# Input layer on row halves, copies shared with ScalarE, passes written out, and pairs that begin later

**Profile.** The page is one execution under the profiler, slowest core; times in us unless marked ns, Lnnn a source line. Parts: engine busy times, 40 slices in busy tenths (PEclk is TensorE's granted clock), DMA queues, the critical chain, the costliest instruction groups (busy, mean ns, idle before and its releaser), DMA issues.

```text
span 1793.9 us, 39590 instructions
## 1 busy us (share of the span) xinstructions
PE 1674.5 (93%) x14208; PEld 1448.4 (81%) x14208; DVE 1185.2 (66%) x2826; ACT 850.8 (47%) x1963; POOL 622.8 (35%) x683
## 2 busy tenths in 40 slices
PE   0789999999999999999999999999999999999996
PEld 0778888889788888978888888888978888888855
DVE  7758486684857658485775848668485765848472
ACT  3216435363544626445362653536354462645564
POOL 4234243242433424243341424324243342424121
PEclk9899999999999999999999999999999999999989
DMA  7222322334232333422333232233423233322222
GB/s 133 36 44 68 73 67 61 68 87 80 61 71 60 77 67 79 84 59 60 65 79 78 68 73 65 63 69 86 80 62 72 61 74 67 79 55 64 57 72 68
DMA packets 219802, 125.28 MB, mean 70 GB/s; under 512 B 118744, under 2 KB 217432, under 8 KB 217432
## 3 DMA queue, kind: packets, MB, share of 16 engines
q1 hardware_dynamic: 219608, 122.76, 31.5%
HBM read 23.59 MB, written 18.87 MB: 24 GB/s over the span
## 4 chain that ended last, share of the span: by engine, by line
PE 31%; issue 29%; POOL 19%; DVE 11%; ACT 4%; SPq 2%; DMA 2%; POOLq 1%; DVEq 0%; ACTq 0%
PE conv_ps L890 12%; POOL yg L431 11%; PE inv_ps L913 6%; PE dw_ps L961 4%; POOL x_lo L424 3%; PE two_ps L903 3%; DVE patches L768 3%; DVE st L583 2%; SPq L360 2%; ACT z L494 2%; PE two_ps L988 2%; POOL xt L415 2%; DMA zside<-z 2%; PE two_ps L930 1%; PE inv_ps L988 1%
## 5 line engine op out<-in xcount | busy, mean ns | idle before, releaser
L890 PE MATMUL conv_ps<-x_hi,taps_lo 128*128 128x288 f32 x1728 | 566.2, 328 | 0.0
L890 PE MATMUL conv_ps<-x_hi,taps_hi 128*128 128x288 f32 x1728 | 529.7, 307 | 21.9 <-DVE taps_lo L833 14.9
L890 PE MATMUL conv_ps<-x_lo,taps_hi 128*128 128x288 f32 x1728 | 530.0, 307 | 0.0
L431 POOL TENSOR_TENSOR yg<-yg,fft_col 80x576 f32<-80x576 f32 x256 | 293.0, 1145 | 487.1 <-ACT yg L508 487.1
L750 DVE COPY z<-inv_ps 64x288 f32<-64x288 f32 (+2 forms) x768 | 332.3, 433 | 58.1 <-PE inv_ps L943 38.2
L890 PEld LDWEIGHTS conv_ps<-x_hi,taps_hi 128*128 128x128 f32 x1728 | 328.5, 190 | 43.9 <-issue 22.9
L890 PEld LDWEIGHTS conv_ps<-x_lo,taps_hi 128*128 128x128 f32 x1728 | 328.5, 190 | 32.2 <-issue 31.4
L890 PEld LDWEIGHTS conv_ps<-x_hi,taps_lo 128*128 128x128 f32 x1728 | 328.3, 190 | 24.8 <-issue 19.1
L508 ACT ACTIVATE yg<-yg 80x576 f32<-80x576 f32 x256 | 175.2, 684 | 298.5 <-DVE yg L738 298.4
L494 ACT ACTIVATE z<-inv_ps 64x288 f32<-64x288 f32 (+2 forms) x768 | 302.6, 394 | 23.9 <-PE inv_ps L943 5.0
L424 POOL TENSOR_TENSOR x_lo<-xt,x_hi 128x288 fp32r<-128x288 f32 x192 | 154.1, 803 | 372.1 <-ACT x_hi L478 372.1
(11 more groups left out here) (109 smaller groups left out, 1736.8 us busy)
## 6 DMA issues: line engine op xcount, KB each, us to landing
zside<-z SPq DMA_DIRECT2D x768, 78.0 KB, 2.8
x<-in_x_dram SPq DMA_DIRECT2D x64, 288.0 KB, 5.9
xb<-x SPq DMA_DIRECT2D x256, 72.0 KB, 2.1
out_dram<-xb SPq DMA_DIRECT2D x64, 288.0 KB, 4.0
dw<-in_dw_taps_dram SPq DMA_DIRECT2D x4, 1024.0 KB, 15.0
wout<-in_w_out_dram SPq DMA_DIRECT2D x8, 4.0 KB, 2.0
zside<-in_c_grid_dram SPq DMA_DIRECT2D x1, 121.5 KB, 2.1
xb<-in_l_weight_dram SPq DMA_DIRECT2D x4, 12.0 KB, 1.7
```

What stands on the lines that cost most here:

```text
L431: pool.tensor_tensor(spectrum[0:NFR, m % YRING], spectrum[0:NFR, m % YRING], fft2_col[0:NFR, GC * m:GC * (m + 1)].unsqueeze(2).broadcast_t ...
L890: done = mm(conv_ps[a % CONV_BANKS][:, 0:CN], taps[:, j, dx, :], data[:, j, :, dx:dx + W], start=(i == 0), stop=(i == MACS - 1))
```

**Timings so far.**

| | before |
|---|---|
| median of 3 runs (us) | 1796.45 |
| lowest, highest (us) | 1791.68, 1802.48 |
| profiled execution, own time (us) | 1796.12 |
| its span (us) | 1793.9 |
| TensorE matmul busy (us, share) | 1674.5, 93% |
| TensorE weight loads busy | 1448.4, 81% |
| VectorE busy | 1185.2, 66% |
| ScalarE busy | 850.8, 47% |
| GpSimd busy | 622.8, 35% |
| granted TensorE clock (share of full speed) | 0.989 |
| chain that ended last | PE 31%, issue 29%, GpSimd 19%, VectorE 11% |

**Task.**

```python
x = x + conv9x9(group_norm(x), gaussian_kernels(weight)) + bias   # L0, 32 -> 32 channels
v = group_norm(x)
v = conv1x1(v, w_in) + b_in                                       # the input layer, 32 -> 64 channels
f = rfft2(patches_8x8(v)) * fft1                                  # forward
y = gelu(concat([f.real, f.imag]))
v = irfft2(complex(y) * fft2)                                     # inverse
v = gelu(depthwise7x7(v, w_dw) + b_dw)                            # dw
x = x + conv1x1(v, w_out) + b_out                                 # turn, project
```

**Change tried.**

1. The input layer is taken in 3 trips (steps 10, 13 and 16) in place of 9 units (steps 9 to 17). Each position is computed by two matmuls, on rows 0 to 63 and on rows 64 to 127, each against a weight of 128 columns, into different banks; each bank gathers three positions.
2. In the first two trips, two of the four banks are copied by ScalarE, and GpSimd adds the bias in place; the other eight banks of a pass stay with VectorE.
3. The passes are written out on SyncE, ScalarE, VectorE and GpSimd, without loops.
4. Steps are taken in pairs from 24 on (before: 20), and inverse and dw alternate within a pair; ScalarE's order follows.
5. The weights of the convolution's spread change, and with them where VectorE's additions, transforms and normalisations stand in the order.

```diff
-WIN_STEP, DFT_STEP, IDFT_STEP, DW_STEP = 9, 18, 20, 24
+WIN_TRIPS = (10, 13, 16)
+WIN_POS = PAIRS // 2
+DFT_STEP, IDFT_STEP, DW_STEP = 18, 20, 24
...
-CONV_WEIGHT = [20 if n == 0 else 3 if n < DFT_STEP else 16 if n < IDFT_STEP else 14 if n < DW_STEP
+CONV_WEIGHT = [20 if n == 0 else 5 if n < 10 else 6 if n < DFT_STEP else 16 if n < IDFT_STEP else 14 if n < DW_STEP
                else 10 if n < DFT_STEP + GROUPS else 12 for n in range(STEPS)]
...
 def taken(n, conv):
-    if not conv or n < IDFT_STEP:
+    if not conv or n < DW_STEP:
         return (n,)
     return () if n % 2 else (n, n + 1)
+def settled(n):
+    return n if n < DW_STEP else n | 1
...
-        win = sb("win", [P, C2, BANDS])
+        win = sb("win", [P, C2, 2])
...
-        NWIN = BR * PAIRS // 2
+        NWIN = 4 * len(WIN_TRIPS)
+        LENT = [(r, bank) for r in range(len(WIN_TRIPS) - 1) for bank in (1, 3)]
...
+        def win_bank(r, bank):
+            third, h = divmod(bank, 2)
+            at = PAIRS * r + WIN_POS * third
+            return (patches[:, :, :].rearrange("p o (q t) -> p o q t", q=BANDS)[:, :, 2 * h:2 * h + 2, at:at + WIN_POS],
+                    win_ps[bank][:, 0:P * WIN_POS].rearrange("p (t o q) -> p o q t", t=WIN_POS, o=C2))
...
# GpSimd
+                    for r in (win_trips(n) if spectral else ()):
+                        for k, (t, bank) in enumerate(LENT):
+                            if t == r:
+                                pool.wait_ge(win_copied, len(LENT) * last + k + 1)
+                                to, _ = win_bank(r, bank)
+                                pool.tensor_tensor(to, to, win_bias(), ALU.add).then_inc(win_biased, 1)
...
-            with pool.Fori(1, B - 1) as it:
+            for it in range(1, B - 1):
                 one_pass(it, True, True, True)
...
# ScalarE
+                    for r in (win_trips(n) if spectral else ()):
+                        for bank in (b for t, b in LENT if t == r):
+                            act.wait_ge(win_done, NWIN * last + 4 * r + bank + 1)
+                            to, product = win_bank(r, bank)
+                            nc.scalar.activation(to, product, ACT.Copy).then_inc(win_copied, 1)
...
                     if len(steps) == 2:
                         gelu_spectrum(last, n - DFT_STEP)
-                        odd_to_z(last, n - IDFT_STEP)
-                        odd_to_z(last, n + 1 - IDFT_STEP)
-                        gelu_pixels(last, n - DW_STEP)
-                        gelu_pixels(last, n + 1 - DW_STEP)
+                        for step in steps:
+                            odd_to_z(last, step - IDFT_STEP)
+                            gelu_pixels(last, step - DW_STEP)
                         gelu_spectrum(last, n + 1 - DFT_STEP)
...
# VectorE
-                    for w in (win_units(n) if spectral else ()):
-                        dve.wait_ge(win_done, NWIN * last + w + 1)
-                        v.tensor_tensor(patches[:, :, :].rearrange("p o (q t) -> p o q t", q=BANDS)[:, :, :, 2 * w:2 * w + 2],
-                                        win_ps[w % 4][:, :].rearrange("p (t o q) -> p o q t", t=2, o=C2),
-                                        bin_row[:, :].unsqueeze(2).unsqueeze(3).broadcast_to([P, C2, BANDS, 2]), ALU.add).then_inc(win_ready, 1)
+                    for r in (win_trips(n) if spectral else ()):
+                        for bank in range(4):
+                            if (r, bank) not in LENT:
+                                dve.wait_ge(win_done, NWIN * last + 4 * r + bank + 1)
+                                to, product = win_bank(r, bank)
+                                v.tensor_tensor(to, product, win_bias(), ALU.add).then_inc(win_ready, 1)
...
# TensorE
                     if m == 0:
-                        pe.wait_ge(win_ready, NWIN * (last + 1))
+                        pe.wait_ge(win_ready, DVE_BANKS[-1] * (last + 1))
+                        pe.wait_ge(win_biased, len(LENT) * (last + 1))
...
-                    for w in (win_units(n) if spectral else ()):
-                        r = 2 * w // PAIRS
+                    for r in (win_trips(n) if spectral else ()):
                         pe.wait_ge(xbn_ready, BR * last + r + 1)
-                        if w >= 4:
-                            pe.wait_ge(win_ready, NWIN * last + w - 3)
-                        if w == 2 and output:
+                        if r:
+                            pe.wait_ge(win_ready, DVE_BANKS[-1] * last + DVE_BANKS[r])
+                            pe.wait_ge(win_copied, len(LENT) * last + 4 * r - DVE_BANKS[r])
+                        elif output:
                             pe.wait_ge(out_ready, UNITS * last)
-                        for t in (2 * w, 2 * w + 1):
-                            j = t % PAIRS
-                            done = mm(win_ps[w % 4][:, BANDS * C2 * (t % 2):BANDS * C2 * (t % 2 + 1)],
-                                      xbn[:, r, 2 * j:2 * j + 2, :].rearrange("p a n -> p (a n)"),
-                                      win[:, :, :].rearrange("p o q -> p (o q)"), start=True, stop=True)
-                        done.then_inc(win_done, 1)
+                        for third in range(2):
+                            for t in range(WIN_POS):
+                                j = WIN_POS * third + t
+                                for h in range(2):
+                                    rows = slice(PX * h, PX * (h + 1))
+                                    done = mm(win_ps[2 * third + h][:, P * t:P * (t + 1)],
+                                              xbn[rows, r, 2 * j:2 * j + 2, :].rearrange("p a n -> p (a n)"),
+                                              win[rows].rearrange("p o q -> p (o q)"), start=True, stop=True)
+                                    if t == WIN_POS - 1:
+                                        done.then_inc(win_done, 1)
...
                     for step in steps:
                         inverse(last, step)
-                    for step in steps:
                         depthwise(last, step)
```

More of the change, by code:

```diff
@@ L90, in taken @@
 def taken(n, conv):
-    if not conv or n < IDFT_STEP:
+    if not conv or n < DW_STEP:
         return (n,)
     return () if n % 2 else (n, n + 1)
+def settled(n):
+    return n if n < DW_STEP else n | 1
 FINISH = {a: n for n in range(STEPS) for a in finished(n)}
+NORMAL = {a: settled(FINISH[a]) for a in range(ACCS) if (a + AHEAD) % PARTS == 0}
+LEAN = {a: settled(FINISH[a] + 1) for a in NORMAL}
+MIX = {a: settled(LEAN[a] + 1) for a in NORMAL}
 SPLIT = []
 for _a in range(ACCS):
-    SPLIT.append(min(STEPS - 1, max([FINISH[_a] + (1 if (_a + AHEAD) % PARTS else 3), *SPLIT[-1:]])))
+    SPLIT.append(min(STEPS - 1, max([settled(FINISH[_a] + (3 if _a in NORMAL else 1)), *SPLIT[-1:]])))
 assert PARTS * (CHUNKS - 1) - AHEAD in [a for n in range(STATS_STEP + 8) for a in finished(n)]
@@ L197, in build @@
         xbn_ready = sem("xbn_ready")
-        win_done, win_ready = sem("win_done"), sem("win_ready")
+        win_done, win_ready, win_copied, win_biased = sem("win_done"), sem("win_ready"), sem("win_copied"), sem("win_biased")
         dft_done, idft_done = sem("dft_done"), sem("idft_done")
@@ L206, in build @@
         stored = sem("stored")
-        NWIN = BR * PAIRS // 2
+        NWIN = 4 * len(WIN_TRIPS)
+        LENT = [(r, bank) for r in range(len(WIN_TRIPS) - 1) for bank in (1, 3)]
+        DVE_BANKS = [4 * r - sum(t < r for t, _ in LENT) for r in range(len(WIN_TRIPS) + 1)]
         X1_ADDS = CHUNKS * ADDS[-1]
@@ L224, in wait_xt, with win_bias, win_trips @@
                 engine.wait_ge(xt_dve, DVE_PARTS * (CHUNKS * i + s) + j - POOL_PARTS + 1)
-        def win_units(n):
-            return range(n - WIN_STEP, n - WIN_STEP + 1) if 0 <= n - WIN_STEP < NWIN else range(0)
+        def win_bank(r, bank):
[3 more added lines that the diff above has]
+                    win_ps[bank][:, 0:P * WIN_POS].rearrange("p (t o q) -> p o q t", t=WIN_POS, o=C2))
+        def win_bias():
+            return bin_row[:, :].unsqueeze(2).unsqueeze(3).broadcast_to([P, C2, 2, WIN_POS])
+        def win_trips(n):
+            return [r for r, step in enumerate(WIN_TRIPS) if step == n]
         def halo_parts(m, c):
@@ L250, in ahead, with new_chunks @@
             return [t for a in range(ACCS) if conv and SPLIT[a] == n for t in target(it, a, prep)]
-        def new_chunks(it, n, conv, prep):
-            return [(i, t // PARTS) for a in range(ACCS) if conv and FINISH[a] == n for i, t in target(it, a, prep) if t % PARTS == 0]
+        def new_chunks(steps, it, n, conv, prep):
+            return [(i, t // PARTS) for a in steps if conv and steps[a] == n for i, t in target(it, a, prep)]
         block = ctx.enter_context(nc.Block())
@@ L375, in _ @@
             one_pass(2, 0, 1, True, True, True, True)
-            with sp.Fori(0, B // 2 - 2) as pair:
-                one_pass(2 * pair + 3, 1, pair + 2, True, True, True, True)
```

(36 more changed lines are left out.)

**Forecast.** TensorE, busy 93% of the span, was taken to set the time through its own instruction stream. The terms -32 - 17 - 5 + 11 + 10 + 3 gave -30 us, so 1766 us, range 1738 to 1790.

**Outcome.**

| | before | after |
|---|---|---|
| median of 4 runs (us) | 1795.8 | 1766.47 |
| lowest, highest | 1791.68, 1802.48 | 1765.69, 1768.02 |
| span of the profiled execution | 1793.9 | 1764.5 |
| mean granted clock | 0.989 | 0.990 |

The account below looks back on a forecast made before the run.

Parts of the forecast that it names:

- The input layer: Convolution input on TensorE: 64-row halves side by side cut it from 7.7 to 5.7 us a pass, saving 32 us in 16 passes.
- The wait of forward for the patches: Forward transform on TensorE waits 22.0 us for the last biased patches; with the last trip at step 16, 17 should go.
- The alternation: Inverse alternating with depthwise: two more changes of tile shape per pair, at some 0.05 us, cost +10 us.
- the waits behind the side transfers: TensorE's 9.3 us of waits behind side transfers and the like: alternating inverse with depthwise should save some 5 us.
- Single steps 20 to 23: Steps taken singly bring two more changes between convolution and transforms a pass, about 0.35 us each: +11 us.
- The first trip behind the last output addition: The input layer's first trip, a step earlier, may wait for the last output addition: +3 us.
- The written-out passes: Writing out the passes without loops was taken to cost or save nothing.
- The way to the other side: Doubled weight loads prevent overlap: 0.107 us a record, 8.7 us a pass (+16), added changes eat saved waits; about 1806 us.

**Why the total was right and several steps were not.**

The main cause of the measured 29 us: the input layer's matmuls on 64 rows run side by side, so that a pass needs 5.2 us of TensorE for it in place of 7.7, and the alternation of inverse and dw keeps that saving from turning into waits for GpSimd. The kernel before took 1795.8 us. Shown by four medians: the kernel before with the new layer alone took 1794.8 us, with the alternation alone 1803.6, with both 1763.5, and the changed kernel with full-row matmuls 1808.8. Neither part alone is a gain worth the name. "The new layer" here takes in the copies shared with ScalarE and GpSimd and the new spread of the convolution.

- The input layer, forecast at 5.7 us a pass and 32 us in all. The mechanism held and the size was somewhat low: 0.064 us a record (forecast 0.065), but 0.19 us a trip for the changes of tile shape and not 0.33. That is 5.2 us a pass, about 39 us in all. The Trainium skill, TensorE: Matmul & The Clock Gate, Part 3, says that matmuls on different row groups run at the same time, with starts some 4 ns apart. The trace agrees in that they overlap; the starts are 7 ns apart in the second and third trip of a pass and 35 ns in the first.
- The wait of forward for the patches, forecast to shrink by 17 of 22.0 us: it shrank by 16.0, to 6.0.
- The waits for GpSimd, not in the forecast, and its largest omission. The inverse's wait for GpSimd's weighting was 7.4 us before, 28.6 in the changed kernel, 50.3 with the alternation taken out, and 51.8 with the new layer alone, where it and a wait of the forward for VectorE's scaling (17.9 us, 1.8 before) took the gain. With the layer alone, in the last pair step of a pass, TensorE comes to the inverses 0.3 us sooner, as 19 convolution matmuls and not 21 stand ahead of them; and ScalarE, through which the group passes on its way to GpSimd, takes it up 4.2 us after its forward and not 2.9. The later ScalarE is the larger part there; what in the change moves it was not tested. The changed kernel has the same 6.2 us from that forward to its inverse, but a dw in between: its wait there is 1.1 us and not 2.0.
- The alternation, forecast as a cost of 10 us in changes of shape against 5 us saved of the waits behind the side transfers: this step failed on both sides. Two inverses and two dw take 3.11 us alternating and 3.16 in blocks, so the changes are free; and with it taken out the kernel took 1789.3 us, 23 more (16 by its fastest execution, as the granted clock was lower in the others). What it saves is the wait for GpSimd, 28.6 us and not 50.3. The wait of dw for its side transfers is longer with it, 14.8 us and not 3.8. The forecast priced it by the waits of the kernel before, where it is indeed a loss (1803.6 us with it alone), and not by the waits that the rest of the change makes.
- Single steps 20 to 23, forecast at +11 us: failed. With pairs there the kernel took 1764.8 us beside 1766.5. The forecast priced a trip more between convolution and transforms by its gaps alone; with pairs there the forward waits 16.9 us for VectorE's scaling, where it waits 1.8 with single steps.
- The first trip behind the last output addition, forecast at +3 us: it did not come. The input layer waited 0.7 us for that addition in the whole execution.
- The written-out passes, taken as nothing: right on the kernel before (1794.9 us written out, 1795.8 as it was), wrong in the changed one. With the loops back it took 1798.1 us, 32 more. The new order gives ScalarE work up to the end of a pass: 2.61 us without an instruction at the branch, and the clock at 0.66 in the 5 us behind. With the loops and the old order, the new layer and the alternation took 1763.5 us, so loops cost only where that order is. The Trainium skill, Runtime: NRT & Kernel Launch, Instruction fetch mechanics, says that a taken branch out of the prefetched window stalls until its target is fetched; the trace agrees in that the gap follows the branch, and no run here shows what is fetched in it.
- The way to the other side, 1806 us if the halves did not overlap: it did not come (0.064 us a record and not 0.107). Nor is it the sum of the forecast's own terms, 16 - 17 - 5 + 11 + 10 + 3 = 18, which gives 1814.

By the trace the parts come to -39 (layer), -16 (patches), +21 (waits for GpSimd) and -3 (waits of dw, 17.8 to 14.8), -37 together; the spans differ by 29.4. The other 8 us are in none of these four; they may lie in changes between convolution and transforms and in parts of waits that the modelled ends of matmuls hide, and no run separates them. So the total of 1766 us came out by luck, by cancellation: a cost of 21 us for two things that cost nearly nothing stood in for a wait of 21 us that was not foreseen.

What is not settled: the changed kernel (1766.5) and the one with layer and alternation alone (1763.5) differ by 3 us at most. Single steps, the new order of VectorE and the written-out passes together gain nothing over those two parts. The new layer was always run with the new spread of the convolution and with banks shared with ScalarE and GpSimd. What the spread or the sharing is worth, and which of them makes ScalarE late, is open. Nor was it tested which part of the new order lays the branch bare.

**What to carry to other kernels.**

When TensorE sets the time and a change frees it, list for each stage which chain through the other engines it waits for: will it reach that chain earlier, and does the change put other work ahead on an engine of the chain? The saving lands there unless something else can be put in its place, here a dw between two inverses. Test the parts of a change alone and together: here each part alone was worth nothing or less, and one (the written-out passes) was worth 32 us only because another had exposed the branch. A forecast whose total is right says nothing yet of its terms.

**What the runs showed of the hardware.**

Matmuls on different row halves started out of the order of the program: with the halves of each bank in series, one on rows 0 to 63 started at 855.77, ahead of two on rows 64 to 127 (855.88, 855.99) that the program has before it, and the trip took 1.83 us, not the 2.6 of 24 records one after the other at 0.108, the distance in this trace of neighbours on one half. With the loops put back, TensorE waited 3.11 us, and the granted clock was 0.66 in the 5 us behind, partly at its lower level of 1.2 GHz: 1.7 us more, half as much again as the wait. And a change of tile shape between inverse (80 rows) and dw (128 and 96 rows), on the same 64 columns, showed no cost, 3.11 us for a pair either way.
